# Cross-attention with stacked high and low parts, keys copied from SBUF to SBUF, queries through DRAM

## The edit

The heads now lie in two parts of 8 on 128 rows. For each pair of heads, 96 rows hold the three products of the split stacked one over the other (query high, high, low against key high, low, high), and three more rows hold the mask and the high and low maxima; `shifted` and `rows` each take one matmul where three were. The copies are made by DMA: keys by twelve transfers from SBUF to SBUF, queries by one store to DRAM and six loads. The stacks have three buffers. GpSimd's block-diagonal products are gone, and it makes the low part of the context; the value bias is folded into the projection's bias. The score tiles are 16 of 100 rows instead of 13 of 120 to 125. The order on each engine is new, as the diff shows, and positions run from -1. Removed and added code is cut to its core:

```diff
-PARTS = [(0, 5), (5, 5), (10, 6)]
-PR = 96
+PARTS = [(0, 8), (8, 8)]
+PR = 128
+PAIRS = N2 // 2
+STACK = 6 * D2
+MASK_ROW, MAX_ROW, ROWS = STACK, STACK + 1, STACK + 3
+        k_stack, q_stack = sb("b_k_stack", [ROWS, 3, PAIRS, SC], F32R), sb("b_q_stack", [ROWS, 3, PAIRS, 2, S], F32R)
 # SyncE
+            def stack_queries(x):
+                if live(x):
+                    sp.wait_ge(q_evac, x.n + 1)
+                    sp.dma_start(io["queries"][x.p].rearrange("a t r s -> r (a t) s"),
+                                 raw(q_parts[:, :, :, :]).rearrange("r a t s -> r (a t) s")).then_inc(q_out, 16)
+                    sp.wait_ge(q_out, 16 * x.n + 16)
+                    for copy, part in enumerate((0, 0, 1)):
+                        heads = io["queries"][x.p, part].rearrange("t (j h d) s -> h d (t j) s", j=PAIRS // 2, h=2)
+                        for h in range(2):
+                            r = 2 * D2 * copy + D2 * h
+                            sp.dma_start(raw(q_stack[r:r + D2, x.s, :, h, :]), heads[h]).then_inc(q_in[x.s], 16)
+            def stack_keys(x):
+                if live(x):
+                    sp.wait_ge(k_evac, 2 * x.n + 2)
+                    for copy, part in enumerate((0, 1, 0)):
+                        for j in range(PAIRS // 2):
+                            r, of = 2 * D2 * copy, 2 * D2 * j
+                            sp.dma_start(raw(k_stack[r:r + 2 * D2, x.s, :, :]).rearrange("r (t j) s -> r t j s", t=2)[:, :, j, :],
+                                         raw(k_parts[of:of + 2 * D2, part, :, :])).then_inc(k_in[x.s], 16)
+            def stack_maxima(x):
+                if live(x):
+                    for row, m, made in ((MAX_ROW, max_hi, max_hi_made), (MAX_ROW + 1, max_lo, maxT_evac)):
+                        sp.wait_ge(made, x.n + 1)
+                        sp.dma_start(raw(q_stack[row:row + 1, x.s, :, :, :]).rearrange("o a h s -> o (a h) s"),
+                                     raw(m[:, :])).then_inc(max_in[x.s], 16)
 # TensorE, shifted
-                for i, (k, q) in enumerate(passes(k_hi, k_lo, q_hi, q_lo)):
-                    last = pe.matmul(exp_ps[e % 2][0:n, 0:w], k[0:MAX_ROW + 1, p, part, c0:c0 + n],
-                                     q[0:MAX_ROW + 1, p, col:col + w], start=(i == 0), stop=(i == 2))
+                for i in range(2):
+                    last = pe.matmul(exp_ps[e % 2][0:n, 2 * S * i:2 * S * i + 2 * S], k_stack[:, x.s, 2 * r + i, c0:c0 + n],
+                                     q_stack[:, x.s, 2 * r + i, :, :].rearrange("r h s -> r (h s)"), start=True, stop=True)
 # TensorE, the order of a position
-            def position(b, p):
-                if now: front(b, p)
-                if old: project(b - 2)
-                if now: values(b, p)
...
+            def position(at):
+                now, coming, then, old, far = at(0), at(1), at(-1), at(-2), at(2)
+                if live(coming):
+                    queries(coming)
+                if live(old):
+                    project(old)
+                for e in range(12):
+                    if live(then):
+                        shifted(then, e)
+                    if live(now):
+                        for t in range(4 * e // 3, 4 * (e + 1) // 3):
+                            rows(now, t)
+                    if e in (1, 6) and live(coming):
+                        keys(coming, e // 6)
+                    if e in (4, 7, 10) and live(then):
+                        attend(then, (e - 4) // 3)
+                    if e == 5 and live(old):
+                        turn(old)
+                    if e == 8 and live(old):
+                        route(old)
+                    if e == 11 and live(old):
+                        slots(old)
+                if live(then):
+                    attend(then, 3)
+                if live(far):
+                    turn_x1(far)
+                if live(coming):
+                    values(coming, 0)
+                if live(now):
+                    maxima(now)
+                if live(coming):
+                    values(coming, 1)
+                    values(coming, 2)
+                if live(then):
+                    sums(then)
 # VectorE, the order of a position
+                queries_lo(coming); maxima(now, 0, 2); add_up(old); maxima(now, 2, 4); keys_lo(coming, 0)
+                maxima(now, 4, 6); normalize(old); maxima(now, 6, 10); keys_lo(coming, 1)
+                maxima(now, 10, 13); pick(old); maxima(now, 13, 16); chosen_places(old)
+                maxima_lo(now, then); chosen_slots(old); divide(then)
```

More of the change, by code:

```diff
@@ L424, in _ @@
                       (0, later_weights_lo)])
+Batch = namedtuple("Batch", "n p s half third")
 def cross_attention(nc, io, mem):
-    wq, wp, tally = mem["q_w"], mem["p_w"], mem["tally"]
+    tally = mem["tally"]
     with ExitStack() as ctx:
@@ L508, in run, with known, looped, live @@
         def run(eng, position):
[L511 to L515, removed]
-            for b in range(B - 2, B + 3):
[L517 to L537, removed]
+            def known(b):
+                return lambda d: Batch(b + d, (b + d) % 2, (b + d) % 3, (b + d) // 2, (b + d) // 3)
+            def looped(i, q):
+                return lambda d: Batch(6 * i + (q + d), (q + d) % 2, (q + d) % 3, 3 * i + (q + d) // 2, 2 * i + (q + d) // 3)
+            for b in range(-1, 6):
+                position(known(b))
+            with eng.Fori(1, B // 6) as i:
+                for q in range(6):
+                    position(looped(i, q))
+            for b in range(B - 2, B + 3):
+                position(known(b))
+        def live(x):
+            return not isinstance(x.n, int) or 0 <= x.n < B
+        early = ((ident[:, :], io["ident"]), (q_raw[:, :, :], io["q_w"]), (q_bias_raw[:, :], io["q_b"]), (k_bias[:, :], io["k_b"]))
+        late = ((sum_of[:, :], io["sum_of"]), (wp[:, :, :], io["p_w"]), (earlier[:, :], io["earlier"]), (ones[:, :], io["ones"][:, 0:S]),
                 (number[:, :], io["number"]), (tally[:, :], io["tally"]), (rank[:, :], io["rank"]), (router[:, :, :], io["router"]))
         passes = lambda hi_a, lo_a, hi_b, lo_b: ((hi_a, hi_b), (lo_a, hi_b), (hi_a, lo_b))
+        VALUES = (1, 2, 0)
         block = ctx.enter_context(nc.Block())
@@ L545, in _ @@
         def _(sp):
[L546 to L555, removed]
@@ L609, in _ @@
         def _(pool):
[L611 to L627, removed]
-                                               ALU.mult).then_inc(blk_ready, 1)
-                    if i == 0 and live(b - 2):
-                        pool.wait_ge(var_ready, b - 1)
-                        pool.tensor_tensor(rstd[:, :], veps[:, :], half[:, :], ALU.pow).then_inc(rstd_ready, 1)
-                if live(b - 3):
-                    o = 1 - p
-                    pool.indirect_dma_start(out=io["sorted"], out_offset=bass.IndirectOffsetOnAxis(ap=slot_of[:, o:o + 1], axis=0),
-                                            in_=y[:, o, :], in_offset=None).then_inc(x2_out[o], 16)
@@ new lines, in inverse_root, with position @@
+            def inverse_root(x):
+                if live(x):
+                    pool.wait_ge(var_ready, x.n + 1)
+                    pool.tensor_tensor(rstd[:, :], veps[:, :], half[:, :], ALU.pow).then_inc(rstd_ready, 1)
+            def position(at):
+                if live(at(-3)):
+                    pool.wait_ge(slot_steps, 4 * at(-3).n + 3)
+                inverse_root(at(-2))
+                scatter(at(-3))
+                context_lo(at(2))
+            pool.memset(v_bias[:, :, :], 0.0).then_inc(set_up, 1)
@@ L641, in _, with turn_x1 @@
         def _(pe):
-            first = lambda b: isinstance(b, int) and b == 0
-            def turn_x1(b, p):
-                pe.wait_ge(x1_in[p], 8 * slot(b, p))
-                wait(pe, q_evac, b)
+            first = lambda x: isinstance(x.n, int) and x.n == 0
+            def turn_x1(x):
+                pe.wait_ge(x1_in[x.p], 16 * x.half + 16)
+                wait(pe, k_evac, 2 * x.n)
                 for k in range(KE):
-                    last = pe.transpose(front_ps[:, S * k:S * k + S], x1_nat[:, p, 128 * k:128 * k + 128], ident[0:S, 0:S])
+                    last = pe.transpose(front_ps[:, S * k:S * k + S], x1_nat[:, x.p, 128 * k:128 * k + 128], ident[0:S, 0:S])
@@ L649, in turn_x1, with queries @@
                 last.then_inc(x1T_ready, 1)
-            def front(b, p):
-                pe.wait_ge(c_split, b + 1)
-                wait(pe, max_done, 13 * b)
-                for part in range(3):
-                    for i, (w, c) in enumerate(passes(wk_hi, wk_lo, c_hi, c_lo)):
-                        for k in range(KE):
-                            last = pe.matmul(stream_ps[part][0:PR, 0:SC], w[:, k, PR * part:PR * part + PR], c[:, p, k, :],
-                                             start=(i == k == 0), stop=(i == 2 and k == KE - 1))
-                    last.then_inc(k_ready, 1)
-                pe.wait_ge(x1T_evac, b + 1)
```

(224 more changed lines are left out.)

444 lines of the change are left out of this document (180 added, 264 removed).

## The program it belongs to

```python
q = (x @ q_w + q_b).reshape(b, n, 16, 16)
kv = (context @ kv_w + kv_b).reshape(b, s, 2, 16, 16)
k, v = kv[:, :, 0], kv[:, :, 1]
attn = jnp.einsum('bnhd,bshd->bhns', q, k) * 16 ** -0.5
attn = jnp.where(context_mask[:, None, None, :], -jnp.inf, attn)
attn = jax.nn.softmax(attn, axis=-1)
out = jnp.einsum('bhns,bshd->bnhd', attn, v).reshape(b, n, 256)
x = _layernorm(x + out @ proj_w + proj_b)
```

## Baseline

| | before |
|---|---|
| time, median | 1546.88 us |
| span of the profiled execution | 1544.0 us |
| TensorE busy over the span | 1420.4 us, 92% |
| VectorE busy | 1067.2 us, 69% |
| ScalarE busy | 729.0 us, 47% |
| GpSimd busy | 557.6 us, 36% |
| mean DMA traffic | 43 GB/s |

### One profiled run, no edit

How to read it: one execution, slowest core, us unless ns; L and a number is a source line. 1 busy time by engine, 2 the same in 40 slices (tenths; PEclk the granted TensorE clock), 3 DMA queues, 4 the chain that set the end, 5 groups by cost and what they waited for, 6 DMA issues and landing times. The chain is left out here.

```text
span 1544.0 us, 33929 instructions
## 1 busy us (share of the span) xinstructions
PE 1420.4 (92%) x10786; PEld 1216.9 (79%) x10787; DVE 1067.2 (69%) x2485; ACT 729.0 (47%) x2193; POOL 557.6 (36%) x483
## 2 busy tenths in 40 slices
PE   6999999999975999999999999999999629999997
PEld 5899989999974888888888888888888417777775
DVE  6988998898874777777777777777777413344433
ACT  7888778878841443443443444444344202222221
POOL 2454444545545342343343244244234021122112
PEclk9999999999996999999999999999999859999999
DMA  3000100010003121011111111111100061011000
GB/s 144 12 12 23 33 24 15 26 32 11 21 22 102 50 77 50 27 55 52 40 54 52 27 49 52 49 45 53 48 26 25 9 191 58 30 31 31 29 28 14
DMA packets 39019, 66.82 MB, mean 43 GB/s; under 512 B 7785, under 2 KB 28745, under 8 KB 38442
## 3 DMA queue, kind: packets, MB, share of 16 engines
q1 hardware_dynamic: 33690, 51.39, 10.9%
q0 software_dynamic: 3968, 7.63, 1.6%
q10 hardware_dynamic: 1296, 7.01, 1.4%
HBM read 53.73 MB, written 12.78 MB: 43 GB/s over the span
## 5 line engine op out<-in xcount | busy, mean ns | idle before, releaser
L811 ACT ACTIVATE down<-b_bank 120x300 f32<-120x300 f32 (+3 forms) x384 | 194.1, 506 | 273.8 <-PE b_bank L708 269.6
L952 DVE TENSOR_REDUCE b_neg_max<-b_bank 125x1 f32<-125x361 f32 (+1 forms) x416 | 213.6, 530 | 104.8 <-PE b_bank L690 104.5
L626 POOL TENSOR_TENSOR b_q_hi<-b_qT_hi,b_block_of 96x500 fp32r<-96x500 f32 (+1 forms) x96 | 109.1, 1161 | 444.0 <-DVE b_qT_hi L894 444.0
L312 POOL TENSOR_TENSOR a_diag<-a_probs,a_ident 100x800 f32<-100x800 f32 x64 | 125.3, 1958 | 216.8 <-ACT a_probs L267 216.6
L267 ACT ACTIVATE a_probs<-a_scores,a_neg_max 100x100 f32<-100x100 f32 x512 | 185.7, 366 | 4.3 <-DVE a_share L359 4.2
L1168 PE MATMUL c_bank<-gate_up,c_x_T 128*128 x512 | 158.7, 463 | 0.6 <-ACT c_x_T L1218 0.6
L690 PE MATMUL b_bank<-b_k_hi,b_q_hi 97*125 97x362 f32 (+1 forms) x416 | 142.8, 346 | 2.9 <-DVE b_neg_max L952 1.9
L708 PE MATMUL b_bank<-b_q_hi,b_k_hi 98*120 98x300 f32 (+3 forms) x384 | 142.7, 372 | 0.3
L1168 PEld LDWEIGHTS c_bank<-gate_up,c_x_T 128*128 128x128 f32 x512 | 95.7, 192 | 49.5 <-issue 2.7
L708 PE MATMUL b_bank<-b_q_hi,b_k_lo 98*120 98x300 f32 (+3 forms) x384 | 132.4, 345 | 0.0
L708 PE MATMUL b_bank<-b_q_lo,b_k_hi 98*120 98x300 f32 (+3 forms) x384 | 132.2, 344 | 0.0
(11 more groups left out here) (185 smaller groups left out, 3478.9 us busy)
## 6 DMA issues: line engine op xcount, KB each, us to landing
down<-in_ctxT SPq DMA_DIRECT2D x32, 362.0 KB, 3.0
gate_up<-in_gate_up SPq DMA_DIRECT2D x15, 704.0 KB, 5.5
gate_up<-x SPq DMA_DIRECT2D x64, 100.0 KB
down<-in_down ACTq DMA_DIRECT2D x8, 768.0 KB, 8.8
c_x_tile<-sorted SPq DMA_DIRECT2D x32, 128.5 KB, 2.1
a_x_raw<-in_xT SPq DMA_DIRECT2D x9, 400.0 KB, 4.4
a_x_nat<-in_x SPq DMA_DIRECT2D x8, 400.0 KB
x<-a_y SPq DMA_DIRECT2D x8, 400.0 KB
```

What stands on the lines that cost most here:

```text
L312: pool.tensor_tensor(diag[:, c % 2].rearrange("s i b t -> s (i b) t"), probs[:, c % 2].rearrange("s i b t -> s (i b) t"), eye, ALU.mult).t ...
L626: pool.tensor_tensor(cols, raw(q[:, part, :]).unsqueeze(1).to_broadcast([PR, n, S]), block_of[:, h0:h0 + n].unsqueeze(2).to_broadcast([PR, ...
L811: act.activation(probs[0:n, j, col:col + w], exp_ps[e % 2][0:n, 0:w], ACT.Exp).then_inc(exp_done, 1)
L952: dve.tensor_reduce(neg_max[0:w, t:t + 1], stream_ps[t % 3][0:w, 0:S2], AX_X, ALU.max, negate=True).then_inc(max_done, 1)
```

## Expected

TensorE bounded stage (b) before; a serial chain was to replace it. Over the kernel before: +48 us for waits in 32 batches, about 8 for first position and set-up, about 10 for the clock; forecast 1610 us, range 1525 to 1690.

## Measured

Change in run time: +4.3%.

| | before | after |
|---|---|---|
| time, median | 1546.41 us (1545.93 to 1552.57) | 1613.34 us (1610.45 to 1618.7) |
| ratio | | 1.0428, 95% interval 1.0402 to 1.0454 |
| span of the profiled execution | 1544.0 us | 1612.1 us |
| TensorE busy over the span | 1420.4 us | 1356.2 us |

What follows compares the result with a forecast made beforehand.

Steps and rivals of the forecast that it cites:

- the clock: Granted clock of 0.5 to 0.8 where TensorE is half idle stretches the chain's matmuls: about 10 us more on average.
- the set-up: First position and larger set-up before the steady positions of stage (b): together about 8 us more.
- the chain: Serial waits between engines in stage (b): 24 to 24.5 us a position, 1.5 us over 22.7.
- 11 us without a reduction: Serial part of a position, from last reduction through `sums`, divide and `project` to first `shifted` and `rows`: about 11 us.
- 13 with reductions: Reduction stretch of a position: 16 x 0.53 = 8.5 us plus 4.3 for norm, keys and routing; about 13 with handoffs.
- the time from the last reduction to the end of `sums`: Chain's first part: last reduction, `attend`, `values`, `maxima`, `values`, `sums`, about 5 us, of which `sums` 0.84.
- the order's waits: How TensorE and VectorE wait for each other in stage (b): 1.5 us a position, +48 us in 32 batches.
- TensorE was put at 14 us a position: TensorE's work in stage (b) after the change: estimated 14 us a position, so it stops being the bound.
- VectorE was put at 17: VectorE's work in stage (b): gains little, about 17 us a position stay.
- SyncE's twelve issues of 0.7 us: Twelve key transfers at 0.69 us an issue hold SyncE 8.3 us; claimed not to bound.
- 4 us of slack: Key transfers were to land some 4 us before they are needed.
- The strongest way to the other side: Sums and values overlap the reductions' end better; VectorE bounds, 20 us a position, about 1470 us; chance of faster 0.22.

## Review

### Why the prediction was right, and where its terms were not

The forecast was 1610 us and slower; 1613.3 was measured. The direction and the mechanism, a serial chain that takes over from TensorE, were right. Of the terms of the sum the clock and the set-up were far too small and the chain too large, and that these cancel was luck.

**The main cause: the new order leaves the divide uncovered.** The changed kernel takes 230 us of score matmuls off TensorE (407 to 177) and gets nothing for it, because TensorE stopped being the bound and a serial chain replaced it: last reduction, `sums`, reciprocal and multiply (3.2 us), `project`, first score, first reduction. That is 10.6 us without a reduction in each of the positions of 23.7 us, against 22.8 before. In it TensorE waits 2.49 us for the divide, and behind this pause its granted clock falls. With `sums` ahead of two of the values instead of behind them, which shortens the chain and fills part of the pause, the kernel took 1572.7 us, 41 less, and its stretch from first to last reduction (708.6 us) was that of the kernel before (710.9).

That run does not divide the chain from the clock: `project` was back at 1.97 us, but 116 us of the stretch still lay at the lower clock, against 130, and other matmuls ran at half speed instead. Positions that kept the full clock throughout do divide them. Without the key transfers they had a median of 22.05 us in the order of the change, with useless matmuls in the pause, and of 20.95 with `sums` moved. So moving `sums` is worth 1.1 us a position at full clock, and the low clock costs 1.6 (23.69 against 22.05).

**The clock turned a small gain of the position into a loss, and I had 10 us for it.** The matmuls of `project` behind the pause mostly run at half speed: 3.54 us instead of 1.97, which is the lower of the two levels, 1.2 instead of 2.4 GHz. With eight useless matmuls in that pause (and the key transfers left out) the kernel took 1572.5 us; without them 1609.7. The stretch alone fell by 34.5 us, 1.1 us a position, although the lower clock remained in 12 of 30 positions. The Trainium skill (TensorE: Matmul & The Clock Gate, "What's actually happening") says that the throttled clock is the default and that activity releases it; the trace agrees, for the matmuls in the pause took the time at the lower clock from 137 to 55 us. The forecast priced this from the page's slices, where the granted clock is a mean; the price is read rather from the instructions on the chain that follow a pause.

**Set-up and first position: I had 8 us, the traces show 30.** The first reduction comes 47.6 us behind stage (a) instead of 22.1, which is 25.5, and the first position is 4.3 us longer (21.6 instead of 17.3). VectorE sets three rows of the key stack in 7.3 us and of the query stack in 4.1, although each is only three partitions, and evacuates the first queries right behind. With these sets moved, the one ahead of VectorE's weight work and the other to GpSimd, the kernel took 1601.5 us, 12 less; what of this comes from VectorE's mask multiply, which then no longer waited for GpSimd, is not separated. The forecast had no row of the set-up: the time of a set goes by its length per partition (8688 elements), not by its bytes. The rest was not tested. The trace shows a chain through SyncE in it: the queries' round trip through DRAM (502.5 to 508.3 us), then the twelve key issues (508.8 to 516.7), then the first score at 518.6.

**The chain itself: 1.5 us a position was too much.** The forecast put 11 us without a reduction and 13 with reductions. The 13 were right (802.70 to 815.87). Of the 11, the time from the last reduction to the end of `sums` was put at 5 us and is 3.1 (815.87 to 819.00): much of `attend` and the first values run under the last reductions. With `project` at 1.97 the chain would be 9.0 us and the position about 22.1, shorter than the 22.8 before. The forecast had 48 us for the order's waits and 10 for the clock. The mean position was 22.75 us before and 23.85 after; with the 22.05 at full clock, an estimate for 30 positions is about 21 us gained by the change without its clock, and 54 lost by the clock.

Two estimates that the sum does not use were off too. TensorE was put at 14 us a position and is busy for 19.8 (418.37 us in 21.1 positions), about 18 in positions at full clock. VectorE was put at 17 and is busy for 14.8.

**SyncE's twelve issues of 0.7 us do not bound, as forecast, but the margin was misjudged.** With the key transfers left out, and 46 GB/s of traffic with them, the kernel took 1609.7 us, no measurable gain, and the median position stayed at 23.7 us. I had given the keys 4 us of slack; they have 2.5 by the trace (last issue ends at 821.22, 2.2 us to landing, needed at 825.9). I had forgotten the maxima, which are issued behind the keys on the same queue and have 1.0 us. That matters for whoever mends the order: with `sums` moved and the transfers left out together the kernel took 1559.0 us, 14 less than with `sums` moved alone. That difference is hardly clear of the spread, but the positions at full clock fell from 22.03 to 20.95 us.

**The strongest way to the other side** was 20 us a position by more overlap, about 1470 us. It did not come. With `sums` moved and the key transfers left out the mean position was 21.8 us. Half of its positions came near, with a median of 20.95 us, and those were the ones without the low clock.

### What to carry to other kernels

When a change takes most of the work off the engine that bounds, write down the chain through all engines between one position and the next, for it is what is left, and ask what used to run under its longest link. Here a reduction and a reciprocal that wait for each other across engines cost as much as the matmuls saved, and the pause of TensorE was paid twice, once as a wait and once in the slower matmuls behind it; work that does not matter, moved into the pause, can pay for itself. Price the set-up of new buffers by elements per partition, and look for small transfers queued behind a row of large ones.

### What the runs showed of the hardware that I had not expected

- Behind a pause of TensorE of only 2.5 us the granted clock fell to its lower level in most positions: `project` took 2.76 to 3.61 us in 18 of 21 positions of the steady part. With the pause filled by 1.95 us of matmuls it took 1.97 in 31 of 32 positions.
- In the three other positions `project` took 1.97 us, but they were the longest, 25.1 us instead of 23.7. The clock had been low earlier in them, as here in the middle of one, and scores, attention and values ran at half speed. TensorE had been busy for 12.54 of the 13.80 us before it fell; why it fell there is not shown.

```profile
703.00:716.80 13.80, 12.54 (x118) 10.36 (x120) 8.40 (x22) 6.95 (x15) 3.36 (x3) 0.88 0.54 141
716.80:723.60 6.80, 6.80 (x71) 6.04 (x64) 2.94 (x13) 1.84 (x5) 0.00 (x0) 0.50 0.57 134
```

- A set of three partitions of 8688 fp32 elements took VectorE 7.3 us, and one of 96 partitions of 4800 took GpSimd 4.09, as long as one of 3 partitions of 4800 (4.09): the number of partitions made no difference.
- VectorE's mask multiply (32x361 from uint8) took 4.16 us while GpSimd's set of 4.09 us ran. It took 10.7 to 11.5 us in the three kernels without key transfers, where GpSimd ran sets of 4.10, 0.26 and 7.38 us one behind the other. It took 0.60 in the kernel before and 0.33 where the sets were moved. The Trainium skill (SBUF — State Buffer, "Who interferes with whom") says that VectorE's `tensor_scalar` in a two-port mode and GpSimd exclude each other for the whole instruction. The times of 4.16 and 4.09 agree with that, but the wait can outlast one instruction: over all three sets VectorE did not get its turn.
- VectorE's low part of the value weights took 1.79 us in the changed kernel and 2.20 where the sets were moved, both under GpSimd's low part of the context, and 0.69 in the kernel before. The same page of the Trainium skill says that an instruction of VectorE with two inputs in SBUF contends with a reading one of GpSimd; the trace agrees.
- A transfer of 90.5 KB from SBUF to SBUF cost SyncE about 0.7 us of issue and landed 2.2 us later; 46 GB/s of such traffic left the times of the instructions as they were: 527 ns a reduction with it and 526 without, 560 and 555 an instruction of `project`.
